# Local attention: the norms' lower bound as a maximum over pairs, a shorter Newton step, and new orders on all engines

### Which function is being tuned?

```python
def l2norm(t):
    return t / jnp.maximum(jnp.linalg.norm(t, axis=-1, keepdims=True), 1e-12)
...
q = l2norm(q) * qs
k = l2norm(k) * ksc
q = q * cos * scale + rotate_half(q) * sin * scale
k = k * cos * inv + rotate_half(k) * sin * inv
out = local_attention(q, k, v)          # windows of 32, each looks at itself and the one before
...
for i in range(DEPTH):                  # 6
    x = attn_layer(shift_tokens(x), Wqkv[i], q_scale[i], k_scale[i], Wo[i]) + x
    x = ffn_layer(shift_tokens(x), ln_g[i], ln_b[i], W1[i], b1[i], W2[i], b2[i]) + x
```

### What was edited?

`clamp` was an operation of VectorE with a constant. It is now a maximum over pairs, whose second members hold 1e-24. ScalarE also gives the square of the seed, so that the Newton step is one product and one combined operation on VectorE. Its factor -0.5 is folded into the rotary table on the host. The orders in the slots of POOL, PE, ACT and DVE differ.

```diff
-        ss = sb("ss", [P, 2 * H])
+        ss = sb("ss", [P, 2 * H, 2])
+        ssc = sb("ssc", [P, 2 * H])
+            pool.memset(ss[:, :, 1], 1e-24).then_inc(zeroed, 1)
...
 # POOL, slot
+                if there(j + 3, first, last):
+                    stage(n8, colb, l, j + 3, first)
                 if there(j + 2, first, last):
                     add(n8, j + 2, 0)
                 if there(j, first, last):
                     shift(n8, j, 0)
-                    shift(n8, j, 1)
-                if there(j + 3, first, last):
-                    stage(n8, colb, l, j + 3, first)
                 if there(j + 2, first, last):
                     add(n8, j + 2, 1)
                     add(n8, j + 2, 2)
                 if there(j, first, last):
-                    p_norm(n8, j, 0)
+                    shift(n8, j, 1)
                 if there(j + 2, first, last):
                     add(n8, j + 2, 3)
                 if there(j, first, last):
+                    p_norm(n8, j, 0)
                     p_norm(n8, j, 1)
...
 # PE, slot: the first projection of a block moves to the end of the slot before
-                if there(j + 2, first, last):
-                    qk_proj(n8, j + 2, 0, first)
...
+                if there(j + 3, first, last):
+                    qk_proj(n8, j + 3, 0, first)
...
 # ACT
-                act.activation(lnss[:, :], ss[:, :], ACT.Ln).then_inc(logged, 1)
+                act.activation(lnss[:, :], ssc[:, :], ACT.Ln).then_inc(logged, 1)
                 act.wait_ge(logged, n8[1] + j + 1)
                 act.activation(seed[:, :], lnss[:, :], ACT.Exp, scale=-0.5).then_inc(seeded, 1)
+                act.wait_ge(seeded, n8[2] + 2 * j + 1)
+                act.activation(seed2[:, :], seed[:, :], ACT.Square).then_inc(seeded, 1)
...
 # DVE
             def clamp(n8, j):
                 dve.wait_ge(sq_summed, n8[4] + 4 * j + 4)
-                dve.tensor_scalar(ss[:, :], ss[:, :], 1e-24, None, ALU.max).then_inc(clamped, 1)
+                dve.tensor_reduce(ssc[:, :], ss[:, :, :], AX.X, ALU.max).then_inc(clamped, 1)
+
+            def defect(n8, j):
+                dve.wait_ge(seeded, n8[2] + 2 * j + 2)
+                dve.tensor_tensor(xy2[:, :], ssc[:, :], seed2[:, :], ALU.mult).then_inc(newton, 1)
...
-                dve.wait_ge(seeded, n8[1] + j + 1)
-                dve.scalar_tensor_tensor(half[:, :], seed[:, :], -0.5, ss[:, :], ALU.mult, ALU.mult).then_inc(newton, 1)
-                dve.wait_ge(newton, n8[2] + 2 * j + 1)
-                dve.tensor_tensor(half[:, :], half[:, :], seed[:, :], ALU.mult).then_inc(newton, 1)
-                dve.wait_ge(newton, n8[2] + 2 * j + 2)
+                dve.wait_ge(newton, n8[1] + j + 1)
...
-                dve.scalar_tensor_tensor(rn[:, j % 2, :], half[:, :], 1.5, seed[:, :], ALU.add, ALU.mult).then_inc(rn_ready, 1)
+                dve.scalar_tensor_tensor(rn[:, j % 2, :], xy2[:, :], -3.0, seed[:, :], ALU.add, ALU.mult).then_inc(rn_ready, 1)
...
 # DVE, slot
+                if there(j + 2, first, last):
+                    chunk(n8, j + 2, 0, first)
                 if there(j, first, last):
                     masks(n8, j, 0, first)
-                if there(j + 2, first, last):
-                    chunk(n8, j + 2, 0, first)
-                if there(j, first, last):
                     masks(n8, j, 1, first)
                 if there(j + 2, first, last):
                     sum_sq(n8, j + 2, 0)
                 if there(j, first, last):
                     maxima(n8, j, 0)
+                if there(j + 2, first, last):
+                    chunk(n8, j + 2, 1, first)
+                if there(j, first, last):
                     maxima(n8, j, 1)
                 if there(j + 2, first, last):
-                    chunk(n8, j + 2, 1, first)
+                    chunk(n8, j + 2, 2, first)
                     sum_sq(n8, j + 2, 1)
-                    chunk(n8, j + 2, 2, first)
...
 # host
-    tab = np.stack([qk_scale * cos * scale, qk_scale * sin * scale, cos / scale, sin / scale], 1).astype(f)
+    tab = -0.5 * np.stack([qk_scale * cos * scale, qk_scale * sin * scale, cos / scale, sin / scale], 1).astype(f)
```

More of the change, by code:

```diff
@@ L449, in stage_b @@
         sq = sb("sq", [P, 2, 512])
-        ss = sb("ss", [P, 2 * H])
+        ss = sb("ss", [P, 2 * H, 2])
+        ssc = sb("ssc", [P, 2 * H])
         lnss = sb("lnss", [P, 2 * H])
         seed = sb("seed", [P, 2 * H])
-        half = sb("half", [P, 2 * H])
+        seed2 = sb("seed2", [P, 2 * H])
+        xy2 = sb("xy2", [P, 2 * H])
         rn = sb("rn", [P, 2, 2 * H])
@@ L670, in slot @@
                 if there(j, first, last):
+                    p_norm(n8, j, 0)
                     p_norm(n8, j, 1)
                 if there(j + 2, first, last):
-                    for c in range(4):
-                        norm(n8, j + 2, c)
+                    norm(n8, j + 2, 0)
+                    norm(n8, j + 2, 1)
+                    norm(n8, j + 2, 2)
+                    norm(n8, j + 2, 3)
             def row(l):
@@ L682, in row @@
                 return body
-            pool.wait_ge(zeroed, 5)
+            pool.wait_ge(zeroed, 6)
             with pool.Fori(0, DEPTH) as l:
@@ L784, in slot @@
                     qk_proj(n8, j + 2, 1, first)
-                    qk_proj(n8, j + 2, 2, first)
                 if there(j + 1, first, last):
                     turn_qk(n8, j + 1, 0, first)
-                    turn_qk(n8, j + 1, 1, first)
+                if there(j + 2, first, last):
+                    qk_proj(n8, j + 2, 2, first)
                 if there(j - 1, first, last):
@@ L791, in slot @@
                     pv(n8, j - 1, 1, b2, first)
+                if there(j + 1, first, last):
+                    turn_qk(n8, j + 1, 1, first)
                 if there(j + 2, first, last):
                     qk_proj(n8, j + 2, 3, first)
+                    v_proj(n8, j + 2, 0)
                 if there(j + 1, first, last):
                     turn_qk(n8, j + 1, 2, first)
-                if there(j + 2, first, last):
-                    v_proj(n8, j + 2, 0)
                 if there(j - 1, first, last):
                     out_proj(n8, j - 1)
+                if there(j + 2, first, last):
+                    v_proj(n8, j + 2, 1)
                 if there(j + 1, first, last):
                     turn_qk(n8, j + 1, 3, first)
-                if there(j + 2, first, last):
-                    v_proj(n8, j + 2, 1)
+                if there(j + 3, first, last):
+                    qk_proj(n8, j + 3, 0, first)
             def row(l):
@@ L938, in slot @@
                     square(n8, j + 2, 1, first)
-                    square(n8, j + 2, 2, first)
                 if there(j + 1, first, last):
                     copy_q(n8, j + 1, 0, first)
+                if there(j + 2, first, last):
+                    square(n8, j + 2, 2, first)
+                if there(j - 1, first, last):
+                    copy_ot(n8, j - 1, 0, first)
                 if there(j, first, last):
@@ L944, in slot @@
                 if there(j - 1, first, last):
-                    copy_ot(n8, j - 1, 0, first)
                     copy_ot(n8, j - 1, 1, first)
@@ L950, in slot @@
                     copy_q(n8, j + 1, 1, first)
-                    copy_k(n8, j + 1, 0)
-                if there(j + 2, first, last):
-                    copy_v(n8, j + 2, 0, first)
                 if there(j, first, last):
@@ L956, in slot @@
                 if there(j + 2, first, last):
+                    copy_v(n8, j + 2, 0, first)
+                if there(j + 1, first, last):
+                    copy_k(n8, j + 1, 0)
+                if there(j + 2, first, last):
                     seeds(n8, j + 2)
+                    copy_v(n8, j + 2, 1, first)
                 if there(j + 1, first, last):
                     copy_k(n8, j + 1, 1)
-                if there(j + 2, first, last):
-                    copy_v(n8, j + 2, 1, first)
             def row(l):
@@ L968, in row @@
                 return body
-            act.wait_ge(zeroed, 5)
+            act.wait_ge(zeroed, 6)
             with act.Fori(0, DEPTH) as l:
@@ L1031, in sum_sq @@
                 dve.wait_ge(squared, n8[4] + 4 * j + c + 1)
-                dve.tensor_reduce(ss[:, 8 * c:8 * c + 8], sq[:, c % 2, :].rearrange("p (h d) -> p h d", d=DH), AX.X, ALU.add)\
+                dve.tensor_reduce(ss[:, 8 * c:8 * c + 8, 0], sq[:, c % 2, :].rearrange("p (h d) -> p h d", d=DH), AX.X, ALU.add)\
                    .then_inc(sq_summed, 1)
@@ L1104, in slot @@
             def slot(n8, colb, j, first, last):
-                if there(j, first, last):
-                    masks(n8, j, 0, first)
                 if there(j + 2, first, last):
@@ L1109, in slot @@
                 if there(j, first, last):
+                    masks(n8, j, 0, first)
                     masks(n8, j, 1, first)
@@ L1129, in slot @@
                 if there(j + 2, first, last):
```

(3 more changed lines are left out.)

### Where does the old version spend its time?

The page is one execution under the profiler, slowest core; times in us unless marked ns, Lnnn a source line. Parts: engine busy times, 40 slices in busy tenths (PEclk is TensorE's granted clock), DMA queues, the critical chain, the costliest instruction groups (busy, mean ns, idle before and its releaser), DMA issues. The chain is left out here.

```text
span 4952.5 us, 115202 instructions
## 1 busy us (share of the span) xinstructions
PE 3870.1 (78%) x39477; PEld 2685.6 (54%) x39477; DVE 4060.2 (82%) x8443; ACT 2603.5 (53%) x4957; POOL 3038.1 (61%) x2931
## 2 busy tenths in 40 slices
PE   1000129998999989999899989999899997649997
PEld 1000016776477755777466764777557773537775
DVE  8997849998899978999799988999789997662334
ACT  1000017776477755777377764777467773313332
POOL 5884638987398846988199963989378980000000
PEclk7555559999999999999999999999999998869998
DMA  0001011111011111111111110111111110000000
GB/s 19 0 0 17 9 49 36 40 36 54 23 36 39 37 45 32 36 41 36 39 38 36 40 54 19 40 36 40 41 33 39 36 40 20 0 5 7 11 8 21
DMA packets 74712, 147.11 MB, mean 30 GB/s; under 512 B 24058, under 2 KB 45748, under 8 KB 72244
## 3 DMA queue, kind: packets, MB, share of 16 engines
q1 hardware_dynamic: 74164, 139.97, 9.6%
HBM read 33.44 MB, written 5.77 MB: 8 GB/s over the span
## 5 line engine op out<-in xcount | busy, mean ns | idle before, releaser
L629 POOL TENSOR_TENSOR b_qk<-b_qk,b_m 128x512 f32<-128x512 f32 x768 | 971.2, 1275 | 316.2 <-DVE b_m L1027 315.3
L702 PE MATMUL b_PQ<-b_wqkv,b_xst 128*128 128x512 f32 x1536 | 827.7, 623 | 130.7 <-DVE b_m L1027 44.9
L636 POOL TENSOR_TENSOR b_qk<-b_qk,b_rn 128x512 f32<-128x512 f32 x768 | 776.8, 1043 | 99.7 <-DVE b_rn L1049 99.7
L1024 DVE TENSOR_TENSOR b_qk<-b_PQ,b_tab 128x512 f32<-128x512 f32 x768 | 524.4, 683 | 87.3 <-ACT b_sq L887 79.8
L887 ACT ACTIVATE b_sq<-b_PQ 128x512 f32<-128x512 f32 x768 | 464.1, 605 | 199.6 <-DVE b_ss L1032 98.8
L921 ACT COPY b_PTz<-b_PT 64x512 f32<-64x512 f32 x768 | 443.9, 578 | 219.1 <-PE b_PT L744 213.7
L1027 DVE TENSOR_TENSOR b_m<-b_PQ,b_tab 128x512 f32<-128x512 f32 x768 | 522.4, 680 | 5.8 <-POOL b_qk L629 5.8
L652 POOL TENSOR_TENSOR b_Sm<-b_Sm,b_rinv 128x512 f32<-128x512 f32 x384 | 401.3, 1045 | 191.9 <-DVE b_rinv L1072 191.9
L1032 DVE TENSOR_REDUCE b_ss<-b_sq 128x8 f32<-128x512 f32 x768 | 502.8, 675 | 0.0
L720 PEld LDWEIGHTS b_PT<-identf,b_qk 128*128 128x128 f32 x3072 | 364.5, 141 | 215.0 <-issue 192.5
L702 PEld LDWEIGHTS b_PQ<-b_wqkv,b_xst 128*128 128x128 f32 x1536 | 246.5, 190 | 411.0 <-DVE b_m L1027 239.8
(11 more groups left out here) (245 smaller groups left out, 8021.3 us busy)
## 6 DMA issues: line engine op xcount, KB each, us to landing
b_VS<-b_V SPq DMA_DIRECT2D x192, 384.0 KB, 3.5
b_VS<-b_V SPq DMA_DIRECT2D x192, 128.0 KB, 3.3
b_wqkv<-in_L_ffn_Wqkv_dram SPq DMA_DIRECT2D x6, 1536.0 KB, 7.6
b_tab<-in_rot_dram SPq DMA_DIRECT2D x6, 1024.0 KB, 8.4
d_w<-in_L_ffn_W_dram SPq DMA_DIRECT2D x32, 128.0 KB, 2.1
b_wo<-in_L_ffn_Wo_dram SPq DMA_DIRECT2D x6, 512.0 KB, 4.0
a_X<-in_L_attn_x_dram SPq DMA_DIRECT2D x1, 2048.0 KB, 7.9
x<-a_X SPq DMA_DIRECT2D x1, 2048.0 KB, 6.3
```

Source lines behind the costliest of these rows:

```text
L629: pool.tensor_tensor(x, x, m2[:, c % 2, :], ALU.add).then_inc(summed, 1)
L636: pool.tensor_tensor(x, x, rn[:, j % 2, 8 * c:8 * c + 8].unsqueeze(2).broadcast_to([P, 8, DH]), ALU.mult)\
L702: pe.matmul(PQ[c % 2][:, :], xst[:, j % 2, :], wqkv[:, c * 512:(c + 1) * 512], start=True, stop=True)\
L1024: dve.tensor_tensor(qk[:, j % 2, c * 512:(c + 1) * 512].rearrange("p (h d) -> p h d", d=DH), src, ctab, ALU.mult)
```

### What were the times without the change?

| | |
|---|---|
| time, median of 3 | 4955.29 us (4951.18 to 4958.64) |
| profiled execution: its own time, its span | 4954.34 us, 4952.5 us |
| busy share of the span: PE, DVE, POOL, ACT | 78%, 82%, 61%, 53% |
| costliest group: POOL sum of the rotation's halves, L629 | 971.2 us, 1275 ns each |
| DVE rotation, L1024 and L1027 | 524.4 and 522.4 us |
| DVE sums of squares, L1032 | 502.8 us |

### What did the forecast say?

VectorE was taken to bound the 14.66 us attention slot; relieved to 13.0 to 13.5 us, with GpSimd 13.25 and TensorE 13.6, the slot becomes 13.95. Saving 0.7 us in 192 slots, 135 us, gives 4820 us, range 4730 to 4920.

### What happened to the run time?

Change in run time: -2.2%.

The changed kernel takes 4847.35 us in the median of 4 runs (4842.18 to 4847.82), against 4956.55 us for the kernel before in the same comparison. The ratio is 0.9779, with a 95% interval of 0.9762 to 0.9796. The profiled execution took 4847.67 us and its span is 4845.8 us.

What follows compares the result with a forecast made beforehand.

Steps and rivals of the forecast that it cites:

- The cause: In the attention slot, two 32-column VectorE operations take 1.05 us, unable to pass while GpSimd works; a reduction saves 0.8.
- That VectorE sets the old slot: In the steady attention slot of 14.66 us, VectorE is busy 14.17 us with hardly a gap, so it sets the slot.
- TensorE's need of about 13.6 us: In the attention slot after the change, TensorE needs about 13.6 us; its busy 14.32 before holds some of its own waiting.
- three engines that don't mesh: VectorE, GpSimd and TensorE, this close in the new slot, don't mesh fully, so the slot is about 13.95 us.
- That the plain product may still cost up to 1 us, half of the time,: VectorE's plain product, now between two back-to-back GpSimd operations, may still cost up to 1 us, expected half of the time.
- one microsecond less, as forecast: VectorE's work in a slot: 14.5 us less 1.0, less perhaps 0.5, giving 13.0 to 13.5 us.
- The number of slots times their gain: Over the attention's 192 slots, 0.7 us saved in each, 135 us, leaving about 4820 us.
- The way to the other side: In the attention slots, new orders put off the softmax, TensorE waits; slot 14.9 us, kernel 5000 us; slower had 0.08.
- The lower end of the range: With the attention slot at GpSimd's bound, 13.25 us, the kernel would take near 4730 us.

### Why was the prediction right or wrong?

**The main cause, shown.** In the kernel before, VectorE set the attention's slot, the time for one block of 128 tokens in the steady pipeline, 14.66 us. Its lower bound of the norms, an operation with a constant on 32 columns, took 0.94 us in the mean because it waited for the operation that GpSimd was running. Without that wait the slot falls until TensorE is full. With only this operation made a reduction over pairs (0.22 us), the slot took 14.05 us and the kernel 4850.01 us, against 4950.26; the full change takes 4847.35, against 4956.55.

**The cause was named rightly, the attribution to the arithmetic alone was not.** The prediction said that the reduction would pass beside GpSimd and save 0.8 us (0.72 in the mean, from 0.94 to 0.22), and counted the orders only as a way for GpSimd to work where it had waited. In fact the change holds two cures for one wait. With all new orders and the old arithmetic the kernel took 4841.21 us, with all new arithmetic and the old orders 4842.72, both against 4950.26. The gains don't add, since either one brings TensorE to its limit. The new orders lower that limit, from 14.05 to 13.90 us a slot, but lose as much where a layer's pipeline fills and a loop jumps back: with the new arithmetic a layer takes 556.3 us in the old orders and 556.4 in the new ones. The part of the orders that cures the wait is GpSimd's: with its first softmax normalization moved behind its last sum, and nothing else, the kernel took 4856.77 us, against 4955.55, and the old bound 0.20 us.

**That VectorE sets the old slot** was right: with the bound made a reduction and nothing else, VectorE had 0.76 us less to do and the slot was 0.61 us shorter. The prediction put VectorE at 13.0 to 13.5 us after the change, from 14.5; its busy time is 14.17 in the slot before and 13.28 to 13.41 in the slots after.

**TensorE's need of about 13.6 us** was the mis-sized term, and no row showed it. It is 14.05 us in the old order and 13.90 in the new one; at both its records fill the whole slot. The forecast of 13.95 us for the slot came out of this term together with an allowance for three engines that don't mesh. The sum was near by luck, as the reason given wasn't the one at work: TensorE alone set it. With half of the output projection left out the slot fell to 13.73 us and the kernel to 4801.15 us.

**That the plain product may still cost up to 1 us, half of the time,** was right in kind and narrow in reach. It took 0.61 us in the mean, and over 0.5 us in 96 of the 192 slots. The prediction took the wait for a matter of constant bounds and plain products; the combined operation with two SBUF operands waits as well, and took 0.48 us in the mean of all slots. In the kernel before it took 0.19 us, with GpSimd idle at its start in all 192 slots. The three operations of the bound and the Newton step took 1.30 us a slot, the old four 2.30: one microsecond less, as forecast. But it brought nothing beyond TensorE's limit: with the two Newton operations left out altogether the slot stayed at 13.90 us.

**The number of slots times their gain**, 0.7 us in each of 192 slots or 135 us, was too high. The steady slot gained more, 0.76 us, which would make 146 us, and yet the time fell by 109. From one layer's first bound to the next layer's it went from 574.5 to 556.4 us in the mean, 18.1 us less where 32 slots of the steady gain make 24.3. The rest went in two places, measured by the starts of the bound operation in the two traces, as means over the six layers. One is where the engines' loops over sequences jump back, once in a layer: the three intervals there took 1.35 us more than three steady slots before, and 4.8 us more after. The timeline of the kernel after, there:

```profile
2097.77 0.65 PE L750 MATMUL b_PT<-identf,b_Sm 128*128 128x128 f32 x4 [2.13 <-issue]
2097.97 0.60 ACT L894 ACTIVATE b_sq<-b_PQ 128x512 f32<-128x512 f32 x1 [2.08 <-issue]
...
2102.72 0.69 DVE L1071 TENSOR_TENSOR b_Sm<-b_PS,b_mask 128x512 f32<-128x512 f32 x1 [1.95 <-PE b_PS L738]
```

TensorE stands still for 2.13 us, for nothing that the profile shows, and DVE later for 1.95 us more, until scores are there. TensorE stood still in the kernel before too:

```profile
2008.91 1.02 PE L702 MATMUL b_PQ<-b_wqkv,b_xst 128*128 128x512 f32 x2
...
2010.26 0.59 ACT L881 COPY b_V<-b_PQ 128x512 f32<-128x512 f32 x1
...
2143.28 1.12 PE L702 MATMUL b_PQ<-b_wqkv,b_xst 128*128 128x512 f32 x2 [2.16 <-ACT b_V L881]
```

The profile puts this pause, in the last line, down to ScalarE's copy of v. But in a steady slot, the first two lines, the same matmul starts 1.35 us ahead of that copy, so it doesn't need it. The pause itself isn't new, then; what follows from it is dearer by 3.4 us. It goes mostly with the orders: with the new bound alone the three intervals took 2.5 us more than three steady slots, with the new orders alone 3.9 us more. The other place is the filling of the pipeline: the first three intervals of a layer went from 37.2 to 38.2 us, where the steady gain would make them 2.3 us shorter (36.6 us with the new bound alone, 37.9 with the new orders alone). Together that is 6.7 us a layer, about what is missing (24.3 less 18.1). With the one exchange in GpSimd's order alone the two places measured 3.0 and 36.9 us, so most of the filling's loss lies with the other new orders; which of them, wasn't tried. The Trainium skill, in "Runtime: NRT & Kernel Launch", section "Instruction fetch mechanics", says that a taken branch to code outside what is loaded forces a fetch before execution goes on; the pause of 2.1 us at the jump back, on several engines at once, agrees with that, but no run here separates it.

**The way to the other side**, that TensorE would wait for the softmax because GpSimd's first normalization comes later, did not occur: that very move was worth 99 us by itself. GpSimd did fill its wait, as forecast: its idle time ahead of the softmax's normalizations fell from 191.9 to 15.3 us over the kernel, while that ahead of the sums of halves rose from 316.2 to 386.8. The lower end of the range, near 4730 us for a slot at GpSimd's bound, was a slip: with its 13.25 us in place of 14.66 the same sum gives 4955 less 271, or 4684 us.

### What carries over to other kernels?

A small operation of VectorE that takes as long as a large one is worth a look at what GpSimd was doing: if it ends just behind an operation of GpSimd, either another kind of operation (a reduction, a PSUM operand) or another moment frees it. Before two cures are summed, ask which engine is full next: here TensorE's limit stood 0.61 to 0.76 us below the slot, so that each cure alone gave nearly all there was. Price a pipelined loop from its steady slot, and then its filling and its jumps back by themselves: here they took a quarter of what the steady slots gained.

### What did the runs show of the hardware that wasn't expected?

- A waiting operation of VectorE mostly goes through between two operations of GpSimd that stand back to back: the old bound in 0.18 us, where GpSimd's next one starts within 0.1 us of the last one's end. So the wait is as a rule for the rest of the running operation, and its length depends on the phase: with the old bound 0.11 to 1.03 us of GpSimd's operation were still ahead. It isn't certain: of the 366 slots in three kernels in which the old bound met such a pair, it waited through the second operation too in 3; the first Newton operation did so in 8 of 363. Two of the 3 are in the kernel before; what decides it isn't shown. One of them:

```profile
3070.29 1.38 DVE L1037 TENSOR_SCALAR b_ss<-b_ss 128x32 f32<-128x32 f32 x1
3070.36 1.26 POOL L629 TENSOR_TENSOR b_qk<-b_qk,b_m 128x512 f32<-128x512 f32 x1
```

- A reduction from SBUF to SBUF, 0.22 us for 64 elements to 32, took the same time in all 192 slots with GpSimd running, whether it ended 0.09 us behind GpSimd's operation or 0.54 us ahead of it.
- TensorE's full slot differs by 0.15 us (14.05 against 13.90) between the old and the new order, for the same matmuls at the same granted clock. Of the six projections of a slot two take 0.96 us to the start of the next group in the old order (with the new bound alone) and one takes 0.95 us in the new one; the others take 0.86 us. That is 0.11 of the 0.15 us; no run changed TensorE's order alone.
